# The weight bound moved beside the thirteenth attention group, the identity's block dropped, ScalarE's tables requested ahead

### Which function is being tuned?

```python
x = x + attention(layernorm(x), Wq, Wk, Wv, Wo, bo)      # x: (4, 2048, 256)
x = x + moe(layernorm(x), w1, b1, w2, b2, centroids, w_route)

# attention
q, k, v = (xn @ Wq.T), (xn @ Wk.T), (xn @ Wv.T)           # 16 heads of 16
q, k = rope(q), rope(k)
scores = q @ k.T / 16 + causal_mask                       # softmax over keys
out = softmax(scores) @ v @ Wo.T + bo
# moe: logits = cosine(x, centroids) + x @ w_route.T, the top 2 of 8 kept
#      sum over e of gates[e] * (gelu(x @ w1[e] + b1[e]) @ w2[e] + b2[e])
```

### What does the change do?

The identity is loaded inside the main block, behind the first rows of x, and TensorE waits for it before its first transposes. The Gram products, the operations of VectorE on them and the three turned columns of limits leave the opening; they become three units of the score ring in the thirteenth group (counted from 0, group 12), at steps 3, 5 and 27, and read a copy of the weights and the head mask that are loaded into SBUF again behind the experts' weights. The waits on `gram_step` go from 8 to 6 at the end. ScalarE runs one small square root on a column of constants before its first wait for x and one small exponential behind the opening; their results are not used. The other parts of the diff rename `opening_unit` to `late_unit` and hand `ident` down.

```diff
--- before
+++ after
@@ -88,7 +88,6 @@
         sb("kept", [P, (KEPT + 64) // 4])
         kept = Area(nc, first, first + KEPT)
         ident_sb = kept("ident_sb", [P, P])
-        load_const(nc, ctx, sb, sem, ident, ident_sb)
         bounded = kept("bounded", [1, 1], I32)
         projection = kept.offset
         weights = ExpertWeights(kept, sem)
...
@@ -111,15 +110,6 @@
         self.offset += (4 * math.prod(shape[1:]) + 31) // 32 * 32
         assert self.offset <= self.end, (name, self.offset, self.end)
         return t
-
-
-def load_const(nc, ctx, sb, sem, ident, ident_sb):
-    loaded = sem("ident_loaded")
-    with nc.Block() as block:
-        @block.sync
-        def _(sp):
-            sp.dma_start(ident_sb[:], ident).then_inc(loaded, 16)
-            sp.wait_ge(loaded, 16)
 
 
 class Heads:
...
@@ -321,8 +311,9 @@
 LATER = NCH - AHEAD
 
 
-OPENING_AT = ((14, 14), (14, 27), (14, 29), (15, 4), (15, 9), (15, 12), (15, 20), (15, 22), (15, 29))
-ROUTE, P0A, P0B, T0, ROUTED0, BACK0, P1A, P1B, T1 = range(len(OPENING_AT))
+LATE_AT = ((12, 3), (12, 5), (12, 27), (14, 14), (14, 27), (14, 29), (15, 4), (15, 9), (15, 12), (15, 20), (15, 22),
+           (15, 29))
+GRAM_Q, GRAM_K, LIMITS, ROUTE, P0A, P0B, T0, ROUTED0, BACK0, P1A, P1B, T1 = range(len(LATE_AT))
 
 
 def unit_beside(n):
...
@@ -413,8 +406,9 @@
     xnT = [[homes[u](f"a_xnT{u}{i}", [P, KD, CH], F32R) for i in range(2)] for u in range(2)]
     over_w_in = Area(nc, over_probs.offset, over_probs.end)
     w_in = over_probs("a_w_in", [P, KD, 3 * D])
-    gram = over_probs("a_gram", [P, NT, KD * P])
-    head_sb = over_probs("a_head_mask", [P, D])
+    w_bound = bound_area("g_w", [P, KD, 3 * D])
+    gram = bound_area("g_gram", [P, NT, KD * P])
+    head_sb = bound_area("g_head_mask", [P, D])
     homes = (kept, over_heads)
     cosed = [homes[q](f"a_cosed{q}", [P, KD, CH]) for q in range(2)]
     sined = [homes[q](f"a_sined{q}", [P, KD, CH]) for q in range(2)]
...
@@ -551,10 +546,10 @@
                     sp.dma_start(to[:, c * CH:(c + 1) * CH], source[:, c * CH:(c + 1) * CH]).then_inc(angles_loaded[c], 16)
 
             load_x(0, x_sb[0], x_loaded[0])
+            sp.dma_start(ident_sb[:], ident).then_inc(ident_loaded, 16)
             sp.dma_start(w_in[:], wqkv.rearrange("(k p) n -> p k n", p=P)).then_inc(weights_loaded, 16)
             load_x(1, x_sb[1], x_loaded[1])
             load_angles(0)
-            sp.dma_start(head_sb[:], head_mask).then_inc(head_loaded, 16)
             load_angles(1)
             sp.wait_ge(xn_ready, 1 + LEAD)
             load_x(2, x_sb[0], x_loaded[0])
...
@@ -636,6 +631,8 @@
                             sp.wait_ge(f_parts_stored[q], 32 * LATER)
                         sp.wait_ge(f_v_stored, 16 * LATER)
                         weights.load(sp, *weight_sources)
+                        sp.dma_start(w_bound[:], wqkv.rearrange("(k p) n -> p k n", p=P)).then_inc(bound_loaded, 16)
+                        sp.dma_start(head_sb[:], head_mask).then_inc(bound_loaded, 16)
                 if at == 13:
                     store_chunk(NC * g)
                 if at == 18 and g < LATER:
...
@@ -692,15 +689,9 @@
                 return mm
 
             pe.sem_inc(xnT_summed, LEAD)
+            pe.wait_ge(ident_loaded, 16)
             transposes(0, 0)
-            pe.wait_ge(weights_loaded, 16)
-
-            for t in range(NT):
-                q = t // KD
-                for k in range(KD):
-                    mm = pe.matmul(bank[:, 6 + t // 2, t % 2 * D:(t % 2 + 1) * D], w_in[:, k, t * P:(t + 1) * P], w_in[:, k, q * D:(q + 1) * D],
-                                   start=(k == 0), stop=(k == KD - 1))
-            mm.then_inc(gram_summed, 1)
+
             pe.wait_ge(w_ready, 1)
 
             for n in range(AHEAD):
...
@@ -717,8 +708,6 @@
                     if t == KD - 1 and n + 1 < AHEAD:
                         transposes(n + 1, 1 - u)
                 pe.wait_ge(v_ready, done(n) - 1)
-                if n == 0:
-                    pe.wait_ge(gram_step, 1)
                 for t in range(TT):
                     mm = v_rows(bank[:, 6 + t // 2, (t % 2) * D:(t % 2 + 1) * D], t, u)
                 mm.then_inc(v_summed, 1)
...
@@ -770,8 +759,6 @@
                             pe.wait_ge(o_copied, freed_by[chunk])
                         else:
                             pe.wait_ge(v_ready, done(AHEAD - 1))
-                            if half[chunk] == 1:
-                                pe.wait_ge(gram_step, 5)
                     more = any(later.c == part.c for later in parts[i + 1:])
                     for j in range(JH):
                         mm = pe.matmul(bank[2 * HD * j:2 * HD * (j + 1), 6 + half[chunk], part.queries],
...
@@ -779,9 +766,23 @@
                                        start=(first_of[chunk] == n), stop=(last_of[chunk] == n and not more))
                 mm.then_inc(steps_summed, 1)
 
-            def opening_unit(kind, to):
-
-                if kind == ROUTE:
+            def late_unit(kind, to):
+
+                if kind in (GRAM_Q, GRAM_K):
+                    pe.wait_ge(bound_loaded, 32)
+                    of = slice((kind - GRAM_Q) * D, (kind - GRAM_Q + 1) * D)
+                    for t in range(KD):
+                        rows = slice(of.start + t * P, of.start + (t + 1) * P)
+                        for k in range(KD):
+                            mm = pe.matmul(to[:, 0, t * D:(t + 1) * D], w_bound[:, k, rows], w_bound[:, k, of],
+                                           start=(k == 0), stop=(k == KD - 1))
+                    mm.then_inc(gram_summed, 1)
+                elif kind == LIMITS:
+                    pe.wait_ge(gram_step, 3)
+                    for j in range(3):
+                        mm = pe.transpose(to[0:1, 0, j * P:(j + 1) * P], limits[:, j:j + 1], ident_sb[:])
+                    mm.then_inc(limits_turned, 1)
+                elif kind == ROUTE:
                     opens.route_turned(pe, to[:, 0, :])
                 elif kind in (P0A, P0B):
                     opens.projected(pe, 0, 0, kind - P0A, to[:, 0, :])
...
@@ -819,11 +820,6 @@
             scores(0)
             scores(1)
             scores(2)
-            pe.wait_ge(gram_step, 4)
-            pe.wait_ge(v_ready, done(AHEAD - 1))
-            for j in range(3):
-                mm = pe.transpose(bank[0:1, 7, j * P:(j + 1) * P], limits[:, j:j + 1], ident_sb[:])
-            mm.then_inc(limits_turned, 1)
             for n in range(len(steps)):
                 if n + 1 < len(steps):
                     scores(2 * n + 3)
...
@@ -886,6 +882,8 @@
                 act.wait_ge(parts_stored[u], 16 * STORES * (n // 2 + 1))
                 high(n, u, 0)
 
+            act.wait_ge(consts_set, 1)
+            nc.scalar.activation(tables[:, 0:1], eps[:], ACT.Sqrt)
             act.wait_ge(consts_set, 4)
             spread(0)
             normed(0, 0)
...
@@ -914,6 +912,7 @@
                 if n + 1 < AHEAD:
                     q_high(n + 1, 1 - u)
 
+            nc.scalar.activation(tables[:, 1:2], eps[:], ACT.Exp)
             act.wait_ge(part_low, done(AHEAD - 2) * 2)
             for m in range(2 * len(steps)):
                 act.wait_ge(scores_summed, m + 1)
...
@@ -1091,18 +1090,6 @@
             statistics(1, 1)
             factors(1)
             lows(0, 0)
-            dve.wait_ge(gram_summed, 1)
-            dve.wait_ge(head_loaded, 16)
-            nc.vector.tensor_tensor(gram[:], bank[:, 6:8, :].rearrange("p a (t d) -> p (a t) d", d=D), head_sb[:].unsqueeze(1).to_broadcast([P, NT, D]),
-                                    ALU.mult).then_inc(gram_step, 1)
-            nc.vector.tensor_reduce(limits[:, 2:3], w_in[:].rearrange("p k n -> p (k n)"), AX.X, ALU.max,
-                                    apply_absolute_value=True).then_inc(gram_step, 1)
-            dve.wait_ge(gram_step, 1)
-            nc.vector.tensor_reduce(row_sums[:], gram[:], AX.X, ALU.add, apply_absolute_value=True).then_inc(gram_step, 1)
-            dve.wait_ge(gram_step, 3)
-            nc.vector.tensor_reduce(limits[:, 0:2], row_sums[:].rearrange("p (q k) -> p q k", q=2), AX.X, ALU.max)\
-              .then_inc(gram_step, 1)
-
             for n in range(AHEAD):
                 u = n % 2
                 if n + 2 < AHEAD:
...
@@ -1117,20 +1104,6 @@
                 dve.wait_ge(rot_ready[1], n + 1)
                 rotate(n, u, 1)
 
-            def bound():
-
-                dve.wait_ge(limits_turned, 1)
-                nc.vector.tensor_reduce(largest[:], bank[0:1, 7, 0:3 * P].rearrange("p (j r) -> p j r", j=3), AX.X, ALU.max)\
-                  .then_inc(gram_step, 1)
-                dve.wait_ge(gram_step, 5)
-                nc.vector.tensor_tensor(within[:, 0:1], largest[:, 0:1], largest[:, 1:2], ALU.mult)
-                nc.vector.tensor_scalar(within[:, 1:2], largest[:, 2:3], WEIGHT_BOUND, None, ALU.is_le).then_inc(gram_step, 1)
-                dve.wait_ge(gram_step, 6)
```

(71 more changed lines are left out.)

### Where does the old version spend its time?

One profiled execution on the slowest core, in us unless ns is written; L12 is line 12 of the kernel. 1 busy time (PEld: TensorE's weight loads), 2 busy tenths in 40 slices (PEclk: granted clock), 3 DMA queues, 4 the chain that ended last, 5 costly groups with the idle time before them and its releaser, 6 DMA issues. The chain is left out here.

```text
span 1646.7 us, 32040 instructions
## 1 busy us (share of the span) xinstructions
PE 1586.3 (96%) x11815; PEld 856.9 (52%) x11815; DVE 760.5 (46%) x1787; ACT 1308.2 (79%) x1541; POOL 796.3 (48%) x644
## 2 busy tenths in 40 slices
PE   6799999999999999999999999999999999999998
PEld 5633433334343343433333333333588888888887
DVE  6632333333343333433311113133388788787887
ACT  4589999898999989999899999999756555465563
POOL 2743644445454454545443433435455555655552
PEclk9899999999999999999999999999999999999999
DMA  5997765727557374573738626710111212112100
GB/s 169 326 204 173 122 122 141 118 100 136 111 124 119 125 138 102 109 136 120 135 84 161 87 52 116 111 38 8 59 40 38 76 38 68 47 38 76 38 23 30
DMA packets 82476, 167.17 MB, mean 102 GB/s; under 512 B 10572, under 2 KB 39412, under 8 KB 74676
## 3 DMA queue, kind: packets, MB, share of 16 engines
q1 hardware_dynamic: 82356, 165.57, 44.9%
HBM read 98.41 MB, written 67.11 MB: 101 GB/s over the span
## 5 line engine op out<-in xcount | busy, mean ns | idle before, releaser
L922 ACT ACTIVATE b_probs<-bank 128x1024 f32<-128x1024 f32 x1088 | 1009.0, 1132 | 82.3 <-PE bank L755 80.7
L1002 POOL TENSOR_TENSOR b_probs<-b_probs,b_tri 128x512 f32<-128x512 f32 (+1 forms) x320 | 337.9, 1070 | 560.3 <-ACT b_probs L922 560.2
L777 PE MATMUL bank<-b_probs,b_v 128*32 128x512 f32 (+3 forms) x5120 | 582.7, 541 | 13.2 <-POOL b_probs L1002 9.5
L755 PE MATMUL bank<-b_q,b_k 48*128 48x512 f32 (+3 forms) x2560 | 436.2, 420 | 13.1 <-DMA b_v<-v_dram 8.6
L755 PEld LDWEIGHTS bank<-b_q,b_k 48*128 48x128 f32 x2560 | 204.8, 185 | 406.6 <-ACT b_probs L922 246.8
L1888 POOL TENSOR_TENSOR c_hid<-c_hid,c_hid 128x512 fp32r<-128x512 f32 x128 | 165.5, 1293 | 184.1 <-ACT c_hid L1852 183.4
L1849 ACT ACTIVATE c_hid<-bank,c_b 128x512 f32<-128x512 f32 x128 | 88.3, 690 | 187.7 <-PE bank L1734 184.9
L1930 DVE SCALAR_TENSOR_TENSOR c_acc<-bank,c_gates,c_acc 128x256 f32<-128x256 f32 x448 | 191.8, 475 | 68.4 <-PE bank L1767 68.0
L777 PEld LDWEIGHTS bank<-b_probs,b_v 128*32 128x32 f32 x5120 | 110.8, 108 | 201.3 <-issue 149.2
L1244 DVE STREAM_TRANSPOSE b_o<-bank 128x512 f32<-128x512 f32 x64 | 45.9, 717 | 364.1 <-PE bank L777 364.1
L1767 PE MATMUL bank<-c_w,c_hid 128*128 128x256 f32 x1536 | 208.6, 285 | 0.0
(11 more groups left out here) (138 smaller groups left out, 1148.5 us busy)
## 6 DMA issues: line engine op xcount, KB each, us to landing
parts_dram<-a_parts SPq DMA_DIRECT2D x64, 512.0 KB, 8.3
b_q<-parts_dram SPq DMA_DIRECT2D x90, 256.0 KB, 8.9
b_k<-parts_dram SPq DMA_DIRECT2D x90, 256.0 KB, 18.7
v_dram<-a_v SPq DMA_DIRECT2D x16, 1024.0 KB, 5.2
b_v<-v_dram SPq DMA_DIRECT2D x15, 1024.0 KB, 24.5
a_x<-x SPq DMA_DIRECT2D x16, 512.0 KB, 4.0
att_dram<-b_on SPq DMA_DIRECT2D x256, 32.0 KB, 1.7
c_att_sb<-att_dram SPq DMA_DIRECT2D x16, 512.0 KB, 4.5
```

What stands on the lines that cost most here:

```text
L755: mm = pe.matmul(scores_slot(m)[:, side, part.columns], k_sb[g % 2][of, pair, part.keys], q_sb[g % 2][of, pair, part.tokens], start=True, ...
L777: mm = pe.matmul(bank[2 * HD * j:2 * HD * (j + 1), 6 + half[chunk], part.queries], v_heads[g % 2][:, part.kb, j, :], probs[(2 * n + j // 2 ...
L922: nc.scalar.activation(probs[m % PB][:], scores_slot(m), ACT.Exp, scale=1.0 / HD).then_inc(probs_ready, 1)
L1002: nc.gpsimd.tensor_tensor(of, of, tri_sb[:].unsqueeze(2).to_broadcast([P, 2, len(steps[n].masked), P]), ALU.mult).then_inc(probs_masked, 1)
```

### How fast was the old version?

| what | before |
|---|---|
| median of three runs | 1647.04 us (1646.71 to 1648.3) |
| profiled execution, its own time | 1648.82 us |
| its span | 1646.7 us |
| PE busy | 1586.3 us, 96% |
| ACT busy | 1308.2 us, 79% |
| DVE busy | 760.5 us, 46% |
| POOL busy | 796.3 us, 48% |
| first exponential begins | 79.64 us |

### What happened to the run time?

The kernel needs nearly the same time, 0.17% less.

The changed kernel takes 1644.08 us (median of 14 runs, 1640.38 to 1647.12), the kernel before, on the same chip, 1647.36 us (14 runs, 1642.79 to 1648.37). The ratio is 0.9983, with a 95% interval of 0.9975 to 0.9991: faster by 2.8 us by the ratio and by 3.3 us by the medians. The predicted time was 1640.2 us, a forecast gain of 6.8 to 7.2 us by the medians before, so less than half of it was there. The profiled executions are 1644.18 us with a span of 1642.4 (before 1648.82 and 1646.7); the spans of this pair are 4.3 us apart. The profiled execution of the kernel before lies 1.5 us above its median, that of the changed kernel at its median, so leads read from this pair come out larger than the timed gain.

The account below looks back on a forecast made before the run. The prediction took a chain across engines (x arriving, normalised, turned, projected, then VectorE's five chunks) as the bound. Head -10.3 us, late units +4, sum -6.3, perhaps a microsecond more gained: 1640.2 us, range 1635.5 to 1644.5.

Parts of the forecast that it names:

- leaving the Gram products out of the opening: Opening: Gram products held TensorE until 21.3 us; without them the query projection ends near 17.9.
- the prediction's terms for them: Opening: x asked for 2.4 us sooner, 1.28 us table load before the first root gone, 1.28 before the first exponential.
- by a shorter opening: Start of the chain: 2.4 us sooner plus the 1.28 us table load, 3.7 us; first turned chunk ready at 14.8.
- the first rotation begins some 9 us sooner: Opening, VectorE: rotation, before at 27.21 us, follows the query projection ending near 17.9, some 9 us earlier.
- 3.1 us for the first projection: Opening, TensorE: the query projection takes about 3.1 us and ends near 17.9.
- the opening brings 10.3 us: Head of the kernel: earlier rotation, some 9 us, plus 1.28 us of exponential table load, give about 10.3 us.
- the late units take 4 us back: Thirteenth group: two Gram units of 2.7 us stall 1.5 us each, limits 0.5 to 1, some 4 us.
- the weights loaded again land in time: Reloaded weights, 0.9 MB more, should land just before they are wanted.
- perhaps a microsecond more is gained: Whole kernel: beyond the sum of -6.3 us, perhaps a microsecond more from the freed start.
- the saturated transfers move along with the rest: From 41 us on: saturated transfers start with the first stored chunk and move along with it.
- The table ahead of the first exponential: Ahead of the first exponential: removing the table load takes 1.28 us more out.

### Why was the prediction half right?

**The main cause of the measured time.** The change gains only 2.8 to 3.3 us, because its largest part gives nothing: leaving the Gram products out of the opening gains some 3 us, where 5.3 were forecast, and working them out later costs 3.5 to 4.4. Taking the weight bound out of the opening and working it out in the thirteenth group is no gain: there TensorE's two Gram units leave ScalarE idle for 1.55 and 1.47 us, and 3.5 us of the lead over the kernel before (8.59 to 5.09) are gone when the limits are done. With these late units left out the kernel took 1639.9 us instead of 1644.08, and its lead did not change in that group. With the identity's block dropped and the tables asked for ahead, but the Gram products left in the opening, it took 1642.91 us: the whole gain comes from these two small parts.

**The sum, by the timed runs.** The prediction added up 10.3 us gained in the opening and 4 given back. By the ratios to the kernel before, the kernel without the late units gains 7.2 us (0.9956), the one with the two small parts alone 4.1 (0.9975), and the whole change 2.8 (0.9983). So the two small parts bring 4.1 where the prediction's terms for them add up to 5.0, the absence of the Gram products from the opening 3.1 where its terms gave 5.3, and the late units take 4.4 back where it said 4. The intervals are 2.6 to 4.4 us wide, so each share is good to a microsecond or two; the term that missed by most is the one for the Gram products.

**That the kernel gets faster, by a shorter opening: right.** The first rows are asked for at 0.75 instead of 3.15 us, the table load of 1.28 us ahead of the first root is done by 2.17 us, and the first turned chunk is ready at 14.80, where 14.8 was forecast.

**That the first rotation begins some 9 us sooner: wrong, 7.5 us, and this is the step that failed.** The prediction took 3.1 us for the first projection from the trace of the kernel before, where it ran right behind the Gram products. Without them it follows a pause of 2.4 us of TensorE and takes 4.67 us (4.49 to 5.31 in six traces without the Gram products); with the identity and the tables changed but the Gram products kept it took 3.09. With extra products ahead of the first transposes these took 1.04 us instead of 1.94, but the pause behind them brought the granted clock down again, to a mean of 0.62 in the projection. The Gram products were not only a burden on the chain; they filled the pause. The Trainium skill, in "TensorE: Matmul & The Clock Gate", section "What's actually happening", has TensorE at 1.2 GHz when idle and at 2.4 after sustained work; the trace agrees by the granted clock of 0.50 and 1.00. In the first 20 us of the changed kernel the column itself reads 1.00 while the same 12 products take 4.67 and then 3.01 us, so at the very start the durations are the better witness. A second part is lost on the way: the first three chunks' rotations had begun 8.8 us apart and now all begin 9.3 apart, with waits of VectorE of about 0.4 us a chunk. By the last chunk the lead is 6.6 us (5.8 to 6.8 in six traces without the Gram products), and 3.6 with them kept.

**That the opening brings 10.3 us: not settled by the traces, 7.2 us by the timed runs.** In the traces with exactly this opening the first finished block comes 8.8, 9.4, 10.5 and 10.9 us sooner than in the one trace of the kernel before. That is more than the rotations gained. In the pair of the first number, 1.28 us are the table of the exponential, and 1.7 are v, which landed 7.7 us after it was asked for instead of 9.4; it landed sooner than 9.4 in the kernel that keeps the Gram products too (7.9). The traced execution of the kernel before was 1.5 us slower than its median, so part of every lead read against it may be a loss of that one execution; where it lost the time is not shown. The stretch at half clock behind the first scores took a part back in this pair: the scores began 8.3 us sooner, and the clock rose about 7.8 sooner.

**That the late units take 4 us back: right in size, 3.5 us** in every trace that has them whole, and 4.4 by the timed runs. A unit is 1.99 us, not 2.7: the old Gram products took 5.36 us for twice the work (2 x 1.99 is 3.98), which points to the slow rate of the opening's first products. The price is TensorE's time beyond ScalarE's stock: with units of half the contraction, 1.13 us long, ScalarE waited 0.69 and 0.79 us. That the weights loaded again land in time was right as well; no engine waits for them.

**That perhaps a microsecond more is gained: not there.** The prediction let the saturated transfers move along with the rest. At the first scores they do: v is asked for 6.5 us sooner and lands 8.3 us sooner. But near 135 us VectorE writes its third attention block, and must wait for an earlier store that stands in line behind those transfers. In the five traced executions with the Gram products gone and this order kept, it could write at 129.2, 130.3 and 130.7 us, which cost TensorE at most 0.6 us, and at 133.8 and 133.9, where TensorE waited 2.2 and 2.8 us, and in one of them a fall of the clock made it 6 us. In the kernel before it wrote at 139.66 and delayed nothing. With that one write moved behind the unit the kernel took 1642.67 us, 1.4 us less by the medians, with intervals that touch. The timed runs leave no trace, so how often the changed kernel itself meets this wait isn't known, and neither is its share of the missing gain.

**What stays open.** Near 1150 us (1142 to 1153) TensorE waits 2.0 us for GpSimd in every trace. The granted clock between 1150 and 1155 us is then 1.00 in the kernel with the two small parts alone, 0.83 in the changed kernel and 0.50 with the extra products, and up to the last block their leads grow by 1.5 us, stay, and fall by 1.4, though the programs do not differ there. From the last block to the end, every variant gives 0.6 to 0.7 us of its lead back whatever it changed, against the one trace of the kernel before; that is not explained.

**The table ahead of the first exponential.** The prediction counted its 1.28 us in full. Without it the kernel took 1645.31 us, 1.2 us more, but with overlapping intervals, and in its trace the first block came no later. The Trainium skill, in "ScalarE: Activation LUTs", section "What ACT_TABLE_LOAD costs", puts a switch at about 2.66 us, with a drain of 1.38 us beside the load of 1.28. Here the load takes 1.28 us and the exponential starts 1.29 us after the load's start (69.30 and 70.59), so the measured 1.29 us is the price of a switch in this kernel, and the page's figure is not borne out.

### What carries over to other kernels?

A computation moved off a chain costs where it lands: price it there by the busiest engine's stock of work, and cut it into pieces no longer than that stock before moving it into a stretch where two engines are both full. What seems to hold a chain up may also fill a pause of TensorE; a duration read behind it will not hold once it is gone. And when the start moves forward, look beyond the saturated transfers for small stores in line behind them that some engine waits on in order. Last, when two executions of one program differ by as much as the gain, take each share from timed runs or from several traces, and not from one pair.

### What did the runs show of the hardware?

- A 2.2 us pause of TensorE was followed by some 10 us at a granted clock of 0.50, in which 8 products took 1.93 instead of 1.06 us; the lead fell by 6 us in all. In another run a pause at the same place (2.8 us of waiting) cost 2.7 us and the clock stayed at 1.00. The same kind of pause cost nearly three times its length in one execution and just its length in another.
- In the changed kernel, stores of 32 KB of attention output took a median of 1.7 us to land over the whole kernel, and 21.5 us (12 of them) between 90 and 136 us, behind loads that filled the queues.
- The same opening brought the first finished block at 85.33, 85.67, 86.80 and 87.41 us in four executions: a lead read from one pair of traces is good to about 2 us there.
- Executions of one program on one chip lay up to 6.7 us apart (1640.38 to 1647.12), more than the gain; the spans of one pair of traces, 4.3 us apart, overstate it.
